# The first weight block laid out unit by unit, sixteen dummy matmuls, and an earlier U3 of pair 1

### Which function is being tuned?

```python
w = weight[adapter_ids]                        # (8, 2048, 2048): one adapter for each batch entry
x = x + einsum('bsi,boi->bso', x, w)           # x: (8, 512, 2048) f32
mask = arange(2048)[None, :] < length[:, None]
y = einsum('bet,bt->be', x, mask) / length     # masked mean of each row
gate = sigmoid(conv1d(y, taps, 'same'))        # 5 taps over the 512 rows
out = x + x * gate[:, :, None]
```

### Which lines change?

The weights of pieces 0 and 1 of each adapter (block B11 of pair 0) are permuted on the host, so that the 128 rows of 4 KB that one unit gathers lie one behind the other; before, a row of unit 0 and a row of unit 1 alternated. `unit_f`, from which the gather's row numbers are made, follows. Two dummy matmuls are added (16 in place of 14). On VectorE `sum_u3` and `take_off_e7` of pair 1 move ahead of the low parts of units 2 and 3 of product 4.

```diff
@@ -59,7 +59,7 @@
-WARM = 14
+WARM = 16
@@ -333,8 +333,8 @@
             nc.gpsimd.iota(unit_f[:, :].rearrange("p (h u) -> p h u", u=2),
-                           pattern=[[2 * P, 2], [1, 2]], base=2 * 2 * P * BLOCKS.index("B11"),
-                           channel_multiplier=2, allow_small_or_imprecise_dtypes=True).then_inc(iota_ready, 1)
+                           pattern=[[2 * P, 2], [P, 2]], base=0, channel_multiplier=1,
+                           allow_small_or_imprecise_dtypes=True).then_inc(iota_ready, 1)
@@ -847,11 +847,11 @@
             for k in range(4):
                 sum_t4(1, k)
-            lo_w(1, 4, 2)
-            lo_w(1, 4, 3)
             sum_u3(1, 0)
             sum_u3(1, 1)
             take_off_e7(1)
+            lo_w(1, 4, 2)
+            lo_w(1, 4, 3)
             for k in range(4, KT):
                 sum_t4(1, k)
@@ -1004,6 +1004,9 @@
     w = np.ascontiguousarray(w).reshape(A, PAIRS * 8, P, PIECE)
 
+    first = w[:, :2].reshape(A, 2, P, 2, UNIT).transpose(0, 1, 3, 2, 4).copy()
+    w[:, :2] = first.reshape(A, 2, P, PIECE)
+
```

### Where does the old version spend its time?

How to read it: one execution, slowest core, us unless ns; L and a number is a source line. 1 busy time by engine, 2 the same in 40 slices (tenths; PEclk the granted TensorE clock), 3 DMA queues, 4 the chain that set the end, 5 groups by cost and what they waited for, 6 DMA issues and landing times.

```text
span 176.4 us, 2433 instructions; the slowest of 8 cores (173.0 to 176.4 us)
## 1 busy us (share of the span) xinstructions
PE 167.4 (95%) x732; PEld 137.5 (78%) x732; DVE 133.6 (76%) x195; ACT 88.9 (50%) x93; POOL 47.0 (27%) x47
## 2 busy tenths in 40 slices
PE   5967999999999999999999999999999999899991
PEld 4845888888888888888888888888888888687880
DVE  1027794699898789999997799997879999952301
ACT  3209564684673535769428669734283590000910
POOL 3888984342211002025253551230000000000000
PEclk9996999999999999999999999999999999999999
DMA  2999999999999999999999999999997055000391
GB/s 9 265 254 370 324 315 323 362 325 330 216 212 219 219 329 320 312 258 206 210 221 177 212 217 212 210 214 216 217 216 152 0 234 182 0 0 0 154 316 69
DMA packets 6796, 37.90 MB, mean 215 GB/s; under 512 B 1152, under 2 KB 1152, under 8 KB 3072
## 3 DMA queue, kind: packets, MB, share of 16 engines
q0 software_dynamic: 5184, 32.51, 73.4%
q1 hardware_dynamic: 1600, 5.25, 8.9%
HBM read 29.36 MB, written 4.19 MB: 190 GB/s over the span
## 4 chain that ended last, share of the span: by engine, by line
PE 86%; DMA 6%; DVE 3%; issue 2%; ACT 1%; DVEq 0%; ACTq 0%
PE psum L876 85%; DMA wblk<-weight,unit_at 5%; DMA adapter_i<-adapter 1%; PE psum L919 1%; PE psum L929 1%; DVE ring_lo L598 1%; DVE x L622 1%; DVE junk L654 1%; ACT ring_hi L437 1%; DVE x L685 0%; DVE junk L663 0%; DVE piece_at L714 0%; DVE unit_at L711 0%; DVEq L653 0%; DVEq L867 0%
## 5 line engine op out<-in xcount | busy, mean ns | idle before, releaser
L876 PE MATMUL psum<-ring_hi,xs 128*128 128x512 f32 x384 | 97.0, 394 | 2.7 <-ACT ring_hi L437 2.7
L876 PEld LDWEIGHTS psum<-ring_hi,xs 128*128 128x128 f32 x384 | 72.9, 191 | 18.3 <-issue 3.1
L437 ACT CAST ring_hi<-wblk 128x1024 fp32r<-128x1024 f32 x48 | 50.1, 1051 | 48.4 <-PE psum L876 25.6
L598 DVE TENSOR_TENSOR ring_lo<-wblk,ring_hi 128x1024 fp32r<-128x1024 f32 x48 | 57.9, 1222 | 12.0 <-ACT ring_hi L437 11.8
L876 PE MATMUL psum<-ring_lo,xs 128*128 128x512 f32 x192 | 51.8, 389 | 0.0
L350 POOL DMA_INDIRECT wblk<-weight,piece_at x22 | 34.2, 1557 | 43.2 <-DVE ring_lo L598 22.9
L876 PEld LDWEIGHTS psum<-ring_lo,xs 128*128 128x128 f32 x192 | 36.0, 188 | 7.5
L876 PE MATMUL psum<-xs 128*128 128x512 f32 x96 | 22.8, 391 | 0.5 <-DVE x L622 0.5
L608 DVE TENSOR_TENSOR xs<-xs,xs 128x1024 fp32r<-128x1024 f32 x14 | 16.7, 1220 | 7.4 <-ACT xs L431 7.4
L876 PEld LDWEIGHTS psum<-xs 128*128 128x128 f32 x96 | 17.9, 188 | 4.5 <-issue 0.9
L431 ACT CAST xs<-xs 128x1024 fp32r<-128x1024 f32 x14 | 14.5, 1048 | 6.7 <-DMA xs<-x 4.8
(11 more groups left out here) (56 smaller groups left out, 56.7 us busy)
## 6 DMA issues: line engine op xcount, KB each, us to landing
wblk<-wblk POOLq DMA_DIRECT2D x4, 1024.0 KB, 13.7
xs<-x POOLq DMA_DIRECT2D x6, 512.0 KB, 19.4
out<-x SPq DMA_DIRECT2D x2, 1024.0 KB, 4.2
xs<-x SPq DMA_DIRECT2D x2, 512.0 KB, 6.5
out<-x SPq DMA_DIRECT2D x1, 768.0 KB, 4.6
out<-x SPq DMA_DIRECT2D x3, 256.0 KB, 3.7
out<-x SPq DMA_DIRECT2D x1, 512.0 KB, 4.2
wblk<-weight,piece_at POOLq DMA_INDIRECT x22, 22.1
```

Of the source, the lines that this page charges most:

```text
L437: nc.scalar.copy(hi_at(n, r, v), w_unit(n, OPERAND[r], v)).then_inc(hi_ready, 1)
L598: nc.vector.tensor_tensor(lo_at(n, r, v), w_unit(n, OPERAND[r], v), hi_at(n, r, v).bitcast(F32), ALU.subtract).then_inc(lo_ready, 1)
L876: mm = nc.tensor.matmul(psum[:, acc, h, :], xs[AREA[r][x_part]][:, rows], w[:, j * ROWS:(j + 1) * ROWS], start=first and j == 0, stop=last ...
```

### How fast was the old version?

| | |
|---|---|
| time, median of 3 runs | 177.64 us (177.61 to 177.92) |
| the profiled execution's own time | 178.0 us |
| its span, slowest core (all cores) | 176.4 us (173.0 to 176.4) |
| PE busy | 167.4 us, 95% of the span |
| PEld busy | 137.5 us, 78% |
| DVE busy | 133.6 us, 76% |
| ACT busy | 88.9 us, 50% |
| POOL busy | 47.0 us, 27% |
| PE in the chain that ended last | 86% |
| the first gather (`wblk<-weight,unit_at`) in that chain | 5% |

### Did it help?

Faster: a run takes 1.6% less time than it did.

| | before | after |
|---|---|---|
| time, median | 177.64 us at first, 178.09 us with the runs beside the changed kernel | 175.26 us (175.18 to 175.67, 6 runs) |
| span, slowest core (all cores) | 176.4 us (173.0 to 176.4) | 173.5 us (171.6 to 173.5) |
| PE busy | 167.4 us | 166.4 us |
| first gather in the chain that ended last | 5% | none |

The ratio is 0.9843 with a 95% interval of 0.9805 to 0.9882: the change makes the kernel 1.6% faster. Executions in which a die ran at a lowered clock from end to end are left out of the ratio.

A forecast was written before the change was run, and what follows sets the result against it. The prediction took TensorE to bound the kernel, with gains only ahead of its first product and in one short wait near the end. Its sum was 177.64 - 1.48 - 0.46 - 0.2 = 175.5 us, range 174.2 to 177.0.

The forecast's parts named there:

- The layout, put at 0.2 us: First block's gathers at the start: rows that lie together may land some tenths earlier, or not; minus 0.2 us.
- The clock, put at 1.48 us: Core 1's first eight matmuls: two more dummies shorten the idle stretch to some 1.5 us, keeping the clock; minus 1.48 us.
- The early U3, put at 0.46 us: Near the end: TensorE no longer stands waiting until the bank is taken off; minus 0.46 us on every core.
- The dummies as a new bound: At the start: if the gather gets much faster, the dummies become the bound and the time nears 174.3 us.
- The feared case: First gathers: contiguous rows land about 1 us later on the slowest core, low clock returns; 178.2 us; slower by over 0.2%: 0.06.

### Why was the prediction right, and where one of its steps was not?

The prediction gave 175.5 us and the kernel took 175.26 us. The largest single cause of the gain is the new layout of the first block. With it alone the kernel took 175.39 us against 177.73 us on the same chip (ratio 0.9882, interval 0.9836 to 0.9927), which is most of what the whole change brings (ratio 0.9843). It acts in two ways: the first weights come earlier, and the core that gets them last idles less, so that its clock falls less often.

It is not the only way to most of the gain. With the layout put back and the two other parts kept, sixteen dummies and the early U3 (`sum_u3` and `take_off_e7` ahead of the low parts), the kernel took 175.69 us (ratio 0.9915, interval 0.9872 to 0.9957). The single gains add up to more than the whole, because layout and dummies both remove the same loss, the fallen clock of the slowest core.

**The layout, put at 0.2 us: the step that failed.** The prediction said that rows that lie together "may land some tenths earlier, or not". In the traces the first cast of weights starts at 10.32 us in place of 12.00 us (means of the eight cores), and the latest start of the products is 12.73 us in place of 14.48 us, 1.75 us earlier. The profile before had a hint of it. This is the DMA view of its core 1, busy tenths and GB/s in 40 slices from 5 to 12 us:

```profile
DMA  9994258999999994879962998926971989897897
GB/s 398 421 398 117 94 211 328 445 375 398 374 421 445 304 234 140 187 211 187 94 70 47 117 117 211 164 70 140 187 117 47 234 257 304 351 304 304 351 375 304
```

From 8 to 10 us the engines are busy in most slices for 0.6 or more and move 47 to 211 GB/s; shortly before, they moved 304 to 445. The rows that the gathers read lay 8 KB apart. A kernel whose first two units both read every second row moved 198 GB/s from 5 to 12 us, against 246 before and 280 after the change.

**The clock, put at 1.48 us: the size was right, the credit only partly.** The prediction took the fall of the clock on the slowest core for something that two more dummies undo. The fall was there and cost what was said: from the first product to the last scaling core 1 needed 158.34 us before and the others about 156.95 us, 1.4 us more. The executions of the kernel before that have a core at a mean clock of 0.990 or lower took 1.7 us more than those that have none. With the old layout, sixteen dummies and the early U3 such a core came in two of ten executions, against eleven of seventeen before. With the new layout and fourteen dummies it came in one of thirteen, and with the whole change in one of six, which at 175.66 us was not slow. So the dummies make it rarer, and the layout does so too without them; the counts are too small to set one above the other.

**The early U3, put at 0.46 us: right in kind, a little small.** From the first product to the last scaling the undisturbed cores went from about 156.95 to about 156.27 us, 0.68 us. The prediction counted the wait alone. The thirty matmuls around it took 7.53 us with the wait and 6.80 us without, 0.73 us; so the stop costs some 0.27 us more than the 0.46 us for which the trace shows TensorE idle. With the new layout and fourteen dummies, timed with and without the early U3, the medians are 174.63 and 175.39 us, 0.76 us apart.

**The dummies as a new bound.** This was named as what would follow a much faster gather, and it did: in the changed kernel the zeroing behind the dummies starts at 11.35 us as a mean, 1.0 us later than before, and five of eight cores start their products right behind it. But the time stayed 1 us above the 174.3 us that the prediction gave for that case. What is missing lies at the other end. The last core to reach its last scaling does so at 169.05 us; with the 3.6 us that every core needed behind it before, the span would be some 172.7 us and the time some 174.4 us, an estimate.

**Why the sum still came out.** By time, the terms in the order in which the prediction took them were not far off: sixteen dummies and the early U3 without the layout brought 2.04 us by the medians, where 1.94 us had been put, and the layout on top of them 0.43 us, where 0.2 us had been put. But that the second number is so small is luck, as two things that the prediction had not counted ran against each other. In the traces of one execution each, before and after, the start of the products on the slowest core gave 2.09 us and the way from there to the last scaling 2.04 us. Against this the end behind it took 1.23 us longer, 4.81 us in place of 3.58 us, which the prediction did not have. The longer ends come where two neighbouring cores reach their last scaling less than 0.6 us apart; in the kernel before no such two were closer than 1.03 us. That the one brings about the other was not tested. Also, the kernel before takes 176.2 us in executions without a fallen clock and 177.9 us in those with one, so its median is no fixed base: by the ratios, dummies and early U3 bring 0.85% (about 1.5 us) and the whole change 1.6% (about 2.8 us), and the intervals of these overlap.

The feared case, that contiguous rows crowd a part of the memory and land about 1 us later, is the reverse of what the runs show: the rows 8 KB apart are the slow ones.

### What carries over to other kernels?

Where a stretch shows DMA engines busy but a low rate, look at the distance of the rows that the transfers in flight read; laying out a tensor on the host so that each gather reads one contiguous stretch cost no device time here and brought 1.2% by itself. Warm-up work ahead of the first product should end about when the first data come: once the data came 1.7 us earlier, sixteen dummies stood in front of the products. Two changes that remove the same loss don't add up: time each of them without the other. On several cores the time is set by the one that starts last, so read the start of every core, and several executions, before a term is sized on one of them. Read the end of every core too: cores that start closer together also end closer together, and here the last stores of such neighbours took up to 1.3 us longer.

### What did the runs show of the hardware?

A stride of 8 KB between rows of 4 KB slows an indirect gather from HBM, with units of the same size: in the stretch from 5 to 12 us the DMA engines moved 246 GB/s with it and 280 GB/s with contiguous rows, and 198 GB/s when the first two units both read even rows.

The stores at the end took longer where cores 0 and 1, 2 and 3, 4 and 5, or 6 and 7 ended together: 3.81 to 4.82 us from the last scaling to the end in the six pairs less than 0.6 us apart, and 3.48 to 3.76 us in the 34 pairs at least 0.9 us apart.

How long TensorE idles does not settle by itself whether its clock falls. It fell behind idle stretches of 2.67 us (kernel before), 2.34 us (old layout, sixteen dummies) and 3.53 us (new layout, fourteen dummies). It stayed full behind 2.56 us on core 4 of the kernel before:

```profile
9.92 1.03 PE L940 MATMUL psum<-junk 128*128 128x512 bf16 x4
13.51 2.09 PE L876 MATMUL psum<-ring_hi,xs 128*128 128x512 f32 x8 [2.56 <-ACT ring_hi L437]
```

What decides it between these lengths, no run shows. The median of the kernel before hangs on it: 176.19 us in the executions without a core at a mean clock of 0.990 or lower and 177.86 us in those with one.

The idle stretch needn't be at the start. Near the end of the run with the new layout, fourteen dummies and the early U3, one core waited 0.76 us, ran sixteen matmuls of 4 columns, and soon after took 2.76 us for six matmuls of 512 columns that take 1.54 us in the changed kernel.
